# Transposing the experts' first products by copying weights to fixed places, with biases by page and gathers without spacing

**Profile.** How to read it: one execution, slowest core, us unless ns; L and a number is a source line. 1 busy time by engine, 2 the same in 40 slices (tenths; PEclk the granted TensorE clock), 3 DMA queues, 4 the chain that set the end, 5 groups by cost and what they waited for, 6 DMA issues and landing times. The chain is left out here.

```text
span 882.6 us, 11235 instructions
## 1 busy us (share of the span) xinstructions
PE 581.6 (66%) x3156; PEld 461.9 (52%) x3156; DVE 436.2 (49%) x1516; ACT 272.0 (31%) x698; POOL 312.3 (35%) x329
## 2 busy tenths in 40 slices
PE   2658548665347998587988887213999997543443
PEld 1432137654234665477877776102899896441222
DVE  2667744635322333666888887640333363320434
ACT  1014493210011222265655553000444443110100
POOL 7000012215640033342066655673000354157370
PEclk9977856855557999788999999555999999776675
DMA  6000045249414112110011111114455565122120
GB/s 214 14 1 0 0 178 202 97 176 426 184 37 119 37 48 60 30 30 17 1 37 37 37 37 37 36 45 123 114 146 148 157 174 151 39 64 66 57 70 31
DMA packets 68794, 76.73 MB, mean 87 GB/s; under 512 B 7808, under 2 KB 59264, under 8 KB 67328
## 3 DMA queue, kind: packets, MB, share of 16 engines
q1 hardware_dynamic: 60032, 58.18, 19.7%
q0 software_dynamic: 8704, 17.85, 7.3%
HBM read 42.19 MB, written 34.08 MB: 86 GB/s over the span
## 5 line engine op out<-in xcount | busy, mean ns | idle before, releaser
L2102 POOL DMA_INDIRECT g_got<-y_sorted,n_pos x96 | 91.1, 949 | 165.7 <-DMA y_sorted<-t_y 103.2
L1453 POOL DMA_INDIRECT x_spread<-s_xn_all,n_pos x96 | 96.6, 1006 | 68.1 <-DVE n_pos L1664 34.0
L2132 PE MATMUL ps<-wexp,t_xT 128*128 x320 | 81.2, 397 | 4.4 <-ACT t_xT L2200 4.4
L2255 DVE COPY t_aT<-ps 128x512 f32<-128x512 f32 x40 | 27.6, 691 | 79.4 <-PE ps L2141 62.3
L2132 PEld LDWEIGHTS ps<-wexp,t_xT 128*128 128x128 f32 x320 | 58.6, 193 | 13.8 <-issue 5.6
L2243 DVE SCALAR_TENSOR_TENSOR h<-g_got,n_wts,h 128x128 f32<-128x128 f32 x96 | 33.8, 352 | 45.5 <-DMA g_got<-y_sorted,n_pos 38.3
L1909 PE MATMUL ps<-w_pT,w_vp 128*128 128x256 f32 x128 | 41.5, 408 | 22.1 <-DVE w_pT L1561 22.1
L2151 PE MATMUL ps<-wexp,t_aT 128*128 x320 | 45.7, 290 | 10.6 <-DVE t_aT L2255 10.6
L2151 PEld LDWEIGHTS ps<-wexp,t_aT 128*128 128x128 f32 x320 | 42.4, 207 | 10.8 <-issue 10.8
L2141 PE MATMUL ps<-csb,t_a 128*128 128x128 f32 x160 | 26.1, 289 | 27.4 <-DVE t_a L2262 16.4
L1217 PE MATMUL ps<-m_w,x_xT 128*128 x80 | 42.6, 616 | 0.0
(11 more groups left out here) (362 smaller groups left out, 1481.9 us busy)
## 6 DMA issues: line engine op xcount, KB each, us to landing
wexp<-in_w SPq DMA_DIRECT2D x8, 1536.0 KB
x_spread<-c_zeros SPq DMA_DIRECT2D x20, 512.0 KB, 2.6
t_xin<-x_spread SPq DMA_DIRECT2D x40, 256.0 KB
y_sorted<-t_y SPq DMA_DIRECT2D x40, 256.0 KB
m_w<-in_w SPq DMA_DIRECT2D x2, 1536.0 KB, 8.7
m_xin<-x_spread SPq DMA_DIRECT2D x10, 256.0 KB
y_sorted<-x_y SPq DMA_DIRECT2D x10, 256.0 KB
x_spread<-s_xn_all,n_pos POOLq DMA_INDIRECT x96
```

The source lines that it names most:

```text
L1453: pool.indirect_dma_start(x_spread, bass.IndirectOffsetOnAxis(ap=pos[:, s, k, j:j + 1], axis=0), xn_all[:, s * AT + j, :], None).then_inc( ...
L2102: pool.indirect_dma_start(got[:, t % SLOTS, k, :], None, ysorted[0:groups * QT * P, :], bass.IndirectOffsetOnAxis(ap=pos[:, t // 2, k, t % ...
L2132: last = pe.matmul(ps[:, 2 + 2 * s + j // 2, (j % 2) * 2 * F1:(j % 2 + 1) * 2 * F1], xT[:, s, j, :], wflat[:, ds(starts[j], 2 * F1)], star ...
L2255: dve.tensor_copy(aT[:, 1 - s].rearrange("p t q -> p (t q)"), ps[:, 1, :]).then_inc(aT_ready, 1)
```

**Timings so far.**

| | us |
|---|---|
| runs of the kernel (three) | 886.26, 893.39, 897.72 |
| median | 893.39 |
| the profiled execution | 884.47 |
| its span, first to last instruction | 882.6 |

**Task.**

```python
# first expert layer, L0_ffn: 8 experts, TOP_K = 2, hidden width 256
h = jnp.einsum('btd,efd->btef', x, fc1_w) + fc1_b
h1, h2 = jnp.split(h, 2, axis=-1)
a = jax.nn.silu(h1) * h2
y = jnp.einsum('bteh,edh->bted', a, fc2_w) + fc2_b
...
# second expert layer, L1_ffn: 64 experts, K = 6, hidden width 128
def _swiglu_ffn(x, wg, wu, wd):
    return jax.nn.silu(x @ wg) * (x @ wu) @ wd
```

**Modification.** In both expert layers the first product changes sides: a weight chunk of 128 columns is loaded into the array and the transposed tokens are the moving side, so the result stands with hidden units on the partitions, as `down` needs it. `turn_a`, its PSUM bank and the copies L1306 and L2255 go. The weight chunks are copied before use to fixed places `wgu` (SBUF to SBUF): per unit of the first loop ACT and DVE each read the offsets into registers and copy two pieces of 128x256 (`gate_weights`, `up_weights`); per group of the second loop the same (`first_weights`, `second_weights`). `down` runs one step earlier and `turn` one step further ahead, in two banks. In the first layer the bias becomes a column per page (`page_bias`, made by four small products in the router): ACT's silu takes it as bias (four operations of 128x128 per unit) and DVE adds it in the multiplication (four of 128x128 per unit). The router's five POOL operations and DVE's copies for the old form go. The gathers of the second layer lose the wait for silu; the two other waits stay. `add_up` moves to `FIRST0 = 12` in the first loop, and in the second to groups 24, 27, 29, 32, 34, 37, 39 (seven tiles in the loop, nine behind it; before eight and eight).

```diff
@@ -854,17 +850,6 @@
-                    pool.wait_ge(loaded, 16 * 6)
-                    pool.tensor_copy(bsplit[:, :], fc1_b[:, :])
-                    pool.drain()
-                    pool.tensor_tensor(rest[64:P, :], fc1_b[64:P, :], bsplit[64:P, :], ALU.subtract)
-                    pool.drain()
-                    pool.tensor_copy(bsplit[64:P, :], rest[64:P, :])
-                    pool.drain()
-                    pool.tensor_tensor(rest[96:P, :], rest[96:P, :], bsplit[96:P, :], ALU.subtract)
-                    pool.drain()
-                    pool.tensor_copy(bsplit[96:P, :], rest[96:P, :])
-                    pool.drain()
@@ -1138,7 +1119,10 @@
                                          skip_group_check=True)
                     last.then_inc(ends_mm, 1)
                     pe.wait_ge(owner_ready, 1)
-                    pe.matmul(ps[:, OWNERS, 0:NT0], copies[:, :], owner[:, :], start=True, stop=True)
+                    pe.wait_ge(loaded, 16 * 6)
+                    for c in range(4):
+                        pe.matmul(ps[:, OWNERS, c * NT0:(c + 1) * NT0], fc1_b[:, c * P:(c + 1) * P], owner[:, :],
+                                  start=True, stop=True)
@@ -1205,61 +1191,50 @@
-                            last = pe.matmul(bank, xT[:, m % 2, (2 * half + j) * P:(2 * half + j + 1) * P],
...
-                    def turn_a(u):
...
-                        for c in range(4):
-                            last = pe.transpose(ps[:, 1, c * P:(c + 1) * P],
-                                                a[:, u % 2, c // 2, (c % 2) * P:(c % 2 + 1) * P], ident)
-                        last.then_inc(a_turned, 1)
...
+                            page = 2 * u + j
+                            x = xT[:, m % 2, (2 * half + j) * P:(2 * half + j + 1) * P]
+                            pe.wait_ge(gate_w, page + 1)
+                            pe.wait_ge(up_w, page + 1)
+                            if page >= 4:
+                                pe.wait_ge(a_ready, page - 3)
+                            for c in range(4):
+                                last = pe.matmul(ps[:, 2 + page % 4, c * P:(c + 1) * P],
+                                                 wgu[:, page % 4, c * P:(c + 1) * P], x, start=True, stop=True)
+                            last.then_inc(hid_mm, 1)
...
-                    pe.wait_ge(loaded, 16 * 6)
                     turn(0)
+                    turn(1)
                     hidden(0)
                     for u in range(UNITS0):
                         if u + 1 < UNITS0:
                             hidden(u + 1)
-                        if u:
-                            down(u - 1)
-                        if u % 2 == 0 and u // 2 + 1 < NG0:
-                            turn(u // 2 + 1)
-                        turn_a(u)
-                    down(UNITS0 - 1)
+                        if u % 2 == 0 and u // 2 + 2 < NG0:
+                            turn(u // 2 + 2)
+                        down(u)
@@ -1267,17 +1242,37 @@
+                            act.copy(wgu[:, page % 4, 0:F0], wflat[:, ds(starts[j], F0)]).then_inc(gate_w, 1)
...
-                        act.activation(act1[:, half], ps[:, 2 + 2 * half:4 + 2 * half, 0:F0], ACT.Silu
-                                       ).then_inc(silu_done, 1)
...
+                        if u and u + 1 < UNITS0:
+                            gate_weights(u + 1)
...
+                            for f in range(2):
+                                last = act.activation(act1[:, page % 2, f, :], ps[:, 2 + page % 4, f * P:(f + 1) * P], ACT.Silu,
+                                                      bias=page_bias[:, f, page:page + 1])
@@ -1293,18 +1288,33 @@
-                        dve.tensor_tensor(a[:, half], act1[:, half], ps[:, 2 + 2 * half:4 + 2 * half, F0:2 * F0], ALU.mult
-                                          ).then_inc(a_ready, 1)
...
-                        dve.tensor_copy(aT[:, half].rearrange("p c q -> p (c q)"), ps[:, 1, :]).then_inc(aT_ready, 1)
...
+                            dve.tensor_copy(wgu[:, page % 4, F0:2 * F0], wflat[:, ds(starts[j] + F0, F0)]).then_inc(up_w, 1)
...
+                        for f in range(2):
+                            last = dve.scalar_tensor_tensor(a[:, page % 4, f, :], ps[:, 2 + page % 4, (2 + f) * P:(3 + f) * P],
+                                                            page_bias[:, 2 + f, page:page + 1], act1[:, page % 2, f, :],
+                                                            ALU.add, ALU.mult)
+                        last.then_inc(a_ready, 1)
+                        if page % 2 and FIRST0 <= u < FIRST0 + EARLY0:
                             add_up(u - FIRST0)
@@ -2052,7 +2064,7 @@
                 wflat = wexp[:, :, :].rearrange("p e c -> p (e c)")
-                FIRST = 25
+                ADDED_AT = {24 + (5 * t + 1) // 2: t for t in range(T)}
@@ -2096,9 +2108,6 @@
                         if t >= SLOTS:
                             pool.wait_ge(added, T + t - SLOTS + 1)
                         for k in range(TOPK1):
-                            nth = needed(0) + 2 + (t * TOPK1 + k) // 2
-                            if k % 2 == 0:
-                                pool.wait_ge(silu_done, UNITS0 + min(nth, NG))
                             pool.indirect_dma_start(
                                 got[:, t % SLOTS, k, :], None, ysorted[0:groups * QT * P, :],
                                 bass.IndirectOffsetOnAxis(ap=pos[:, t // 2, k, t % 2:t % 2 + 1], axis=0)
@@ -2124,45 +2133,39 @@
-                        for j in range(QT):
-                            last = pe.matmul(ps[:, 2 + 2 * s + j // 2, (j % 2) * 2 * F1:(j % 2 + 1) * 2 * F1],
-                                             xT[:, s, j, :], wflat[:, ds(starts[j], 2 * F1)], start=True, stop=True)
+                            pe.wait_ge(a_ready, NT0 + m - 1)
+                        for j in range(QT):
+                            for part in range(2):
+                                last = pe.matmul(ps[:, 2 + 2 * s + part, j * P:(j + 1) * P],
+                                                 wgu[:, m % 3, j, part * F1:(part + 1) * F1], xT[:, s, j, :],
+                                                 start=True, stop=True)
                         last.then_inc(hid_mm, 1)
...
-                            last = pe.transpose(ps[:, 1, j * P:(j + 1) * P], a[:, m % 2, j, :], ident)
-                        last.then_inc(a_turned, 1)
...
-                    for m in range(NG + 2):
+                    turn(1)
+                    for m in range(NG + 1):
                         if m < NG:
                             hidden(m)
-                        if 1 <= m <= NG:
-                            turn_a(m - 1)
-                        if m + 1 < NG:
-                            turn(m + 1)
-                        if m >= 2:
-                            down(m - 2)
+                        if m + 2 < NG:
+                            turn(m + 2)
+                        if m >= 1:
+                            down(m - 1)
@@ -2196,26 +2199,43 @@
+                        if m >= 3:
+                            act.wait_ge(hid_mm, NT0 + m - 2)
+                        for j in range(2):
+                            last = act.copy(wgu[:, m % 3, j, :], wflat[:, ds(starts[j], 2 * F1)])
+                        last.then_inc(first_w, 1)
...
+                    for m in range(NG + 1):
                         s = m % 2
+                        if m + 2 < NG:
+                            first_weights(m + 2)
...
+                                act.wait_ge(a_ready, NT0 + m - 1)
+                            act.activation(act1[:, s].rearrange("p t q -> p (t q)"), ps[:, 2 + 2 * s, :], ACT.Silu
+                                           ).then_inc(silu_done, 1)
+                        if m + 2 < NG:
+                            take_xT(m + 2)
@@ -2246,23 +2266,33 @@
+                        if m >= 3:
+                            dve.wait_ge(hid_mm, NT0 + m - 2)
+                        for j in range(2):
+                            last = dve.tensor_copy(wgu[:, m % 3, 2 + j, :], wflat[:, ds(starts[j], 2 * F1)])
+                        last.then_inc(second_w, 1)
...
-                                dve.wait_ge(down_mm, UNITS0 + m - 2)
-                            dve.tensor_copy(aT[:, 1 - s].rearrange("p t q -> p (t q)"), ps[:, 1, :]
-                                            ).then_inc(aT_ready, 1)
...
-                            up = ps[:, 2 + 2 * s:4 + 2 * s, :].rearrange("p b (t c) -> p (b t) c", t=2)[:, :, F1:2 * F1]
-                            dve.tensor_tensor(a[:, s], act1[:, s], up, ALU.mult).then_inc(a_ready, 1)
-                        if m >= FIRST and (m - FIRST) % 2 == 0:
-                            add_up((m - FIRST) // 2)
...
-                    for t in range((NG - FIRST) // 2 + 1, T):
+                        if m + 2 < NG:
+                            second_weights(m + 2)
```

(32 more changed lines are left out.)

177 lines of the change are left out of this document (82 added, 95 removed).

**Outcome.** The edit saved 5.8% of the run time.

| | us |
|---|---|
| the changed kernel, four runs | 836.24 to 842.21, median 840.05 |
| the kernel before, four runs | 886.26 to 897.72, median 890.57 |
| ratio | 0.942, 95% interval 0.934 to 0.950 |
| profiled execution, its span | 836.24, 834.4 |

The forecast was 850, the range 828 to 886. Busy times of the changed kernel by stretch (start:end, length, then each engine's busy time and records, PEclk, DMA share, GB/s): from the first turn of the first loop to the attention's first product, from the second layer's first fetch to the first gather, and from there to the end.

What follows compares the result with a forecast made beforehand. PE was taken to bound both expert loops up to the first gather, no engine the rest; terms -2 - 15 - 13.5 - 7 = -37.5 on the profiled 884.5 gave 847, plus 3 made 850, range 828 to 886.

Steps and rivals of the forecast that it cites:

- Router, -2: Router: without five POOL bias operations the first scatter starts earlier, saving 0 to 4 us, taken as 2.
- First loop, -15: First expert loop: PE's unit falls from 3.90 to 2.89 us, 20 us less, partly given back; -10 to -18.
- Second loop to the first gather, -13.5: Second loop before gathers: step 3.12 instead of 3.62 us, and down one step sooner; -10 to -14.
- Behind the first gather, 183: Second layer's last stretch: 120 us gathers, 35 and 12 gaps, 16 last sums; 178 to 191 against 190.2.
- The first gather near 662: Sign in the profile after: the second layer's first gather starts near 692.5 - 30 = 662 us.
- the hold: Gather runs without gaps delay PE's results to ACT and DVE: run length less 4.8 to 15.3 us, plus 1.3 to 3.3.
- The -7 behind the first gather: Second layer's last stretch: 183 us against 190.2, a gain of 7, between 0 and 12.
- No hold: Rival, 7%: behind the first gather, gathers flow unheld, 127 us instead of 190; about 794 in all.
- Holds that eat the gain: Rival, 17%: each second-layer gather batch holds the loop its whole run, +21 us; about 878, up to 900.
- DVE's copies: Rival, 8%: second loop's 80 weight copies on DVE slow POOL's gathers; about 920 us.

Runs made afterwards that it cites:

- e5: The kernel before with DVE adding up a tile every third group from 24 instead of every second from 25: 864.5 us, ratio 0.970.
- e1: The changed kernel with the old spacing back, every second gather of the second layer waiting for one more group's silu: 822.8 us, ratio 0.926.
- e8: The changed kernel with each second-layer gather replaced by POOL clears of a spare tile and the gather's place: 794.2 us, run one time.
- e10: e6 with one more DVE copy of 128x1024 from SBUF to SBUF per group: 819.7 us, run one time.
- e7: The changed kernel with second-layer gathers fetching 32 columns of a row instead of 128, a quarter of the bytes: 842.5 us, run one time.
- e9: e6 with the eight shared-expert units moved from the tail into the loop as steps: 808.0 us, ratio 0.907.
- e2: The changed kernel with POOL draining and clearing a spare tile of 128x1024 after every four second-layer gathers: 859.7 us.
- e3: The kernel before with only the gathers' wait for silu removed: 888.7 us, ratio 0.9996.
- e6: The changed kernel with the old spacing as in e1 and DVE's sums every third group from 24: 824.4 us.

**Why the prediction was right, point by point.**

- **Router, -2.** The first scatter went from 213.08 to 206.94; from there to the first turn it then took longer, and the first loop begins 271.40 - 268.05 = 3.4 earlier. About 2 of it was there before the router's part that changed (the last root of the router's norm starts at 204.14, before at 206.44, in code that didn't change). The term is right within 1.
- **First loop, -15.** Measured 94.2 to 76.4, -17.8. The step per unit (2.89) came out at 2.90. Executions of one code differ here: the old first loop took 94.2, 96.4 and 96.7 in three traces, the new one 73.5 to 78.7 in nine. Their middles lie 21 apart, outside the -10 to -18 of the term, and about the 20 that PE alone gave. So what I gave back for ACT, DVE and the fill was too much: DVE's weight copy took 0.29 where I had bounded it by 0.42; ACT's took 0.41 (0.40 said), and its silu with a bias by page, dearer than said, 0.37 instead of 0.30:

```profile
L1300 DVE COPY x_wgu<-m_w 128x256 f32 x40 | 10.1, 292 | 8.8 <-PEq L749 4.4 <-issue 2.2 <-PE ps L1204 1.2
L1254 ACT COPY x_wgu<-m_w 128x256 f32 x40 | 14.3, 406 | 7.9 <-PEq L749 7.7
L1270 ACT ACTIVATE x_act<-ps,m_page_bias 128x128 f32<-128x128 f32 x80 | 24.4, 367 | 17.2 <-PE ps L1204 16.2 <-issue 0.8 <-remote 0.2
```

- **Second loop to the first gather, -13.5.** Measured 85.9 to 71.0, -14.9, with a step of 3.12. ACT at 2.6 did not become the bound.
- **Behind the first gather, 183.** Measured 181.6: 120 of gathers, gaps of 7.2, 6.1, 8.2, 5.5, 11.3 and 7.9 (46, said 35 + 12), 17 at the end (said 16). The five gaps while the loop ran make 38.3 (said 35) and the one behind it 7.9 (said 12), so the terms held. What ended them did not quite: two of the five were waits for sums, which I had expected only behind the loop. As forecast, ACT stood up to 10.2 us within the runs, and DVE up to 13.9.
- **The first gather near 662.** It came at 652.8. Besides the 1.4, 2.8 and 1.4 by which router, first and second loop beat their terms, the attention between the layers, whose code is the same, was 3.6 us shorter (last scatter at 238.7 behind the attention's first product before, 235.1 after). In the other kernels it took 235.6 to 240.9, so that is the spread of executions, not the change.
- **Sum.** The profile went from 884.5 to 836.2, -48 against -37.5: 2.8 and 1.4 more from the two loops, 1.4 and 1.6 from router and last stretch, and 3.6 from the attention. Medians: -50.5 of 890.6. Over all traces the attention's 3.6 is spread, and the first loop's 21 instead of 17.8 stands in its place: the first loop is the term that was furthest out.
- **What I read wrongly.** I took the gaps between the pairs of the earlier trace rows as the price of the spacing alone, with the hold as the key to the stretch. The 13.56 which I quoted from the earlier trace rows for the length of a sum was the better clue: 38 us of the old loop were DVE's wait for gathers (e5). And I priced holds only in the form in which they stand in the changed kernel, so the forecast was right while the edit that made them cost 17 us (e1). The -7 behind the first gather is thus the difference of two larger effects that I did not see apart: 25 us won before the spacing goes (190.1 to 164.9), in which the moved sums, to which I gave no term, may have the larger part (e5), and 17 lost by taking it away. The number is right because I counted runs and gaps as they would stand; of what made it up I knew only half.
- **The rivals.** No hold: the loop was held as said; e8 shows about what it would have been, 794 where I had 794. The match to the unit is luck: e8's 96 clears took 128 us where I had 120, and the last sums 5 where I had 7. Holds that eat the gain: the pauses behind each run let the loop go, as I argued. DVE's copies: the Trainium skill, page "SBUF — State Buffer", section "Who interferes with whom", has VectorE and GpSimd exclude each other at the shared ports. The 1.40 of e10 agrees with an exclusion that lasts as long as the copy; the page's factor of five was not seen in any gather, and beside the copies of 0.30 the gathers were longer by 0.00 to 0.02 us.

**What to carry to other kernels.**

Where one engine's stream of indirect transfers shares a stretch with a PE loop, pace it by the loop's own progress, and see to it that whoever consumes the transfers asks no sooner than that pace delivers: both numbers belong together, and wrong they make a circle in which each engine seems to wait for another. Move PE work that stands behind such a stream to where the stream is paced. And test each edit of a joint change by taking it away: here the change without its missing pace gave some 66 us (e1), and the missing pace took 17 back.

**What the runs showed of the hardware.**

A run of indirect transfers by POOL, one every 1.25 us without a pause, holds back a PE loop beside it. In the loop with the new products (changed kernel, e7, e9) PE's records, which follow each other in 0.11 us elsewhere, come with standstills of up to 2.2 us between them; within the loop the first in a run begins 6.2 to 8.2 us after the run's start. They add up with the length of the runs: 30.7 us of the loop with runs of 12 and one of 6 (changed kernel), 6.5 with runs of 6 (e9), 0.7 and 0.3 with fours that have 1.9 to 4.1 us between them (e1, e2). In the loop with the old products PE's waits without a releaser are few (none in the kernel before, 8.9 us in three in e3); there it is the results that reach ACT and DVE late, once by 30 us, where a product whose record ends at 794.0 was copied at 824.8. It is not the bytes (a quarter of them in as many packets: the same, e7), nor POOL's being busy (clears: nothing, e8), nor a fetch of code (none in the first hold), nor PE's clock, which was 1.00 when the standstills began. The clock fell in them: over the loop it was 0.81 in the changed kernel and 1.00 in e6, and PE was busy 77.3 us for 531 records in the one and 61.8 for 530 in the other:

```profile
652.83:761.74 108.91, 77.31 (x531) 70.39 (x530) 34.45 (x92) 41.60 (x90) 54.77 (x58) 0.81 0.42 112
660.66:726.70 66.04, 61.76 (x530) 59.45 (x529) 33.05 (x86) 39.95 (x90) 36.42 (x39) 1.00 0.62 166
```

By what path the transfers reach PE, whether by POOL's issuing or by the packets that it starts, and the shortest pause that prevents it, stay open. A drain on POOL behind four indirect transfers waits for them, 1.8 to 3 us (e2).
